# Two stacked cross-attention layers on one core: the matmuls that place the row maxima run three or four schedule steps behind their split, and the maxima end two or three steps earlier

### What is the reference?

```python
q, k_t, v_t = heads(x @ W_q), heads(text @ W_k), heads(text @ W_v)      # 20 heads of 16
probs_t = softmax(einsum('bhsd,bhtd->bhst', q, k_t) * attn_scale)       # 512 queries x 1020 keys
text_out = einsum('bhst,bhtd->bhsd', probs_t, v_t)
attn_scores = einsum('bhsd,bhnd->bhsn', q, k_ip) * attn_scale           # 4 more keys
qsem = l2norm(einsum('bhst,bte->bhse', probs_t, text))                  # probabilities x context, 512 wide
fused = attn_scores + 0.5 * einsum('bhse,bne->bhsn', qsem, ip_n)
ip_out = einsum('bhsn,bhnd->bhsd', softmax(fused) * mask, v_ip)
x1 = (text_out + ip_out) @ W_out + b_out + x
```

### Which lines change?

The due step of the max_rows matmuls becomes a table by phase of the group: one step behind the split in the lead as before, three in the woven part, four in the tail. The margins of `MAX_SPAN` grow from 7 to 9 steps in the woven part and from 9 to 12 in the tail. The spans stay, and so do the first two groups, whose rows follow their split at once. No instruction is added or removed; only the order in the list changes.

```diff
-MAX_SPAN = {"lead": (8, 4), "woven": (12, 7), "tail": (8, 9)}
+MAX_SPAN = {"lead": (8, 4), "woven": (12, 9), "tail": (8, 12)}
+ROWS_BEHIND = {"lead": 1, "woven": 3, "tail": 4}
...
-    def maxima(g, rest=1):
+    def maxima(g):
...
         def neg_task():
             o.add("neg", g)
-            if rest:
-                urgent.append((now[0] + rest, rows_task))
+            if g < 2:
+                rows_task()
             else:
-                rows_task()
+                urgent.append((now[0] + ROWS_BEHIND[phase(start_of[g])], rows_task))
...
-    rest, top = first_v[5:], maxima(0, rest=0) + maxima(1, rest=0)
+    rest, top = first_v[5:], maxima(0) + maxima(1)
```

### What did one profiled run look like?

The page is one execution under the profiler, slowest core; times in us unless marked ns, Lnnn a source line. Parts: engine busy times, 40 slices in busy tenths (PEclk is TensorE's granted clock), DMA queues, the critical chain, the costliest instruction groups (busy, mean ns, idle before and its releaser), DMA issues.

```text
span 3763.9 us, 65090 instructions
## 1 busy us (share of the span) xinstructions
PE 3510.4 (93%) x24688; PEld 2923.8 (78%) x24688; DVE 2153.6 (57%) x5505; ACT 1690.4 (45%) x3724; POOL 1055.8 (28%) x889
## 2 busy tenths in 40 slices
PE   6999999999999999999998999999999999999877
PEld 3878878877777778778787787877888888888644
DVE  4444445556555565655655556555565655555777
ACT  0333323444443444444444344544444555455655
POOL 2111010333332222323332322233323222222344
PEclk8999999999999999999999999999999999999988
DMA  5428324235432224226542222423543222222131
GB/s 171 121 75 74 92 79 125 62 67 72 79 105 73 54 64 120 56 73 70 72 125 60 61 61 60 125 60 69 78 57 79 52 45 49 65 47 53 38 85 39
DMA packets 637727, 283.25 MB, mean 75 GB/s; under 512 B 462604, under 2 KB 592476, under 8 KB 637410
## 3 DMA queue, kind: packets, MB, share of 16 engines
q1 hardware_dynamic: 637416, 279.08, 35.0%
HBM read 199.96 MB, written 79.04 MB: 74 GB/s over the span
## 4 chain that ended last, share of the span: by engine, by line
PE 82%; DVE 12%; issue 2%; DMA 2%; ACT 1%; POOL 1%; SPq 0%; POOLq 0%; DVEq 0%; ACTq 0%
PE acc L883 8%; PE acc L890 8%; PE acc L885 7%; PE acc L886 7%; PE acc L891 7%; PE acc L884 6%; PE score L853 4%; PE spare L934 3%; PE score L934 3%; PE score L855 3%; PE av L921 3%; PE av L925 3%; PE score L971 2%; PE spare L971 2%; PE score L1007 2%
## 5 line engine op out<-in xcount | busy, mean ns | idle before, releaser
L1076 ACT ACTIVATE prob<-score 128x512 f32<-128x512 f32 x1219 | 730.3, 599 | 1773.2 <-PE score L855 1771.1
L1380 POOL TENSOR_TENSOR prob_lo<-prob,prob_hi 128x512 fp32r<-128x512 f32 x593 | 772.7, 1304 | 1655.3 <-ACT prob_hi L1079 1655.1
L883 PE MATMUL acc<-tok_v,prob_hi 128*128 128x300 f32 x2240 | 929.9, 415 | 1.2 <-POOL tok_lo L1409 0.7
L885 PE MATMUL acc<-tok_lo,prob_hi 128*128 128x256 f32 (+1 forms) x2560 | 763.2, 298 | 0.6 <-POOL tok_lo L1409 0.6
L890 PE MATMUL acc<-tok_v,prob_lo 128*128 128x278 f32 (+1 forms) x2560 | 750.8, 293 | 8.5 <-DVE prob_lo L1141 8.5
L1079 ACT ACTIVATE prob_hi<-score 128x512 fp32r<-128x512 f32 x1219 | 725.4, 595 | 0.0
L886 PE MATMUL acc<-tok_lo,prob_hi 128*128 128x256 f32 (+1 forms) x2560 | 722.4, 282 | 0.0
L891 PE MATMUL acc<-tok_v,prob_lo 128*128 128x256 f32 (+1 forms) x2560 | 721.4, 282 | 0.0
L884 PE MATMUL acc<-tok_v,prob_hi 128*128 128x256 f32 x2240 | 631.9, 282 | 0.0
L1141 DVE TENSOR_TENSOR prob_lo<-prob,prob_hi 128x512 fp32r<-128x512 f32 x687 | 497.3, 724 | 93.1 <-ACT prob_hi L1079 91.9
L885 PEld LDWEIGHTS acc<-tok_lo,prob_hi 128*128 128x128 f32 (+1 forms) x2560 | 489.2, 191 | 9.3 <-issue 7.5
(11 more groups left out here) (265 smaller groups left out, 5090.8 us busy)
## 6 DMA issues: line engine op xcount, KB each, us to landing
k_ring<-k_scr SPq DMA_DIRECT2D x160, 384.0 KB
tok_v<-v_scr SPq DMA_DIRECT2D x160, 176.0 KB, 3.3
v_ring<-v_scr SPq DMA_DIRECT2D x160, 148.5 KB, 3.4
ctx_t<-in_ctxT SPq DMA_DIRECT2D x8, 2048.0 KB, 10.1
q_ring<-q_scr SPq DMA_DIRECT2D x160, 96.0 KB
v_scr<-v_stage SPq DMA_DIRECT2D x32, 440.0 KB, 2.5
k_scr<-part_bf SPq DMA_DIRECT2D x32, 384.0 KB, 2.5
v_scr<-v_stage SPq DMA_DIRECT2D x36, 330.0 KB, 9.3
```

What stands on the lines that cost most here:

```text
L883: e.matmul(out_a[:, 0:SEG + VCOLS], p_hi, tok_v[0:kk, c, seg, v_lo:v_lo + SEG + VCOLS], start=first, stop=False)
L885: e.matmul(out_a[:, t0:t0 + SEG], p_hi, tok_lo[0:kk, c, seg * SEG:(seg + 1) * SEG], start=False, stop=False)
L1076: e.activation(prob[:, es, :], bank_s[:, :], ACT.Exp, scale=SCALE)
L1380: e.tensor_tensor(prob_lo[:, ps, :], prob[:, es, :], prob_hi.bitcast(F32)[:, ps, :], ALU.subtract).then_inc(s_low[1], 1)
```

### How long did it take before?

| | before |
|---|---|
| time, median of 3 | 3769.2 us (3766.31 to 3769.49) |
| time of the profiled execution | 3765.7 us |
| its span | 3763.9 us |
| mean granted TensorE clock | 0.977 |
| TensorE matmul busy | 3510.4 us (93%) |
| VectorE busy | 2153.6 us (57%) |
| ScalarE busy | 1690.4 us (45%) |
| GpSimd busy | 1055.8 us (28%) |
| TensorE share of the chain that ended last | 82% |
| VectorE share of that chain | 12% |

### What was expected?

TensorE was taken to set the pace in the woven part (busy 942.75 of 1000 us), VectorE to be busier in the tail. Gains of 57 + 13 = 70 us gave 3769 - 70 = 3699 us, range 3665 to 3738.

### What happened to the run time?

Run time went down by 1.7%.

| | before | after |
|---|---|---|
| time, median of 4 | 3768.3 us (3766.3 to 3769.5) | 3704.6 us (3702.5 to 3705.2) |
| ratio | 1 | 0.983 [0.9813, 0.9847] |
| span of the profiled execution | 3763.9 us | 3703.4 us |
| lead, to the first second-layer product | 662.2 us | 662.6 us |
| woven stretch, to the first score in `acc1` | 2857.5 us | 2800.7 us |

The account below looks back on a forecast made before the run.

Parts of the forecast that it names:

- The main cause: Woven part: TensorE, in list order, stands still 70.9 us for VectorE's unfinished split, plus 5.9 us for a late reduction.
- The size in the woven stretch: Woven part: 57 of 77 us of waits gained, the rest turning into waits for other evictions through banks and VectorE's queue.
- The step that named the lever: Woven part: two more steps of nearly 3 us between split and rows cover its waits, none there over 2.9 us.
- The step on the margin itself: Margin grows by the same two steps, so rows still come as far ahead of the first score matmul as before.
- The tail: Tail: 38.1 us of such waits, a third (13 us) gained; VectorE is busier there, so TensorE gives part back.

### Why was the prediction right, and which of its steps was not?

**The main cause.** TensorE walks its list in order, and at 61 of the 129 woven groups it stood still until VectorE had finished the split of the maxima: 72.5 us in the woven stretch before, 84.3 us with a reduction ahead of it, and 5.9 us after. With the order of before kept and only this wait taken away (the matmuls read the parts of the group before, from a second buffer), the kernel took 3712.3 us, ratio 0.9843 [0.9825, 0.9862], against 0.983 [0.9813, 0.9847] for the change. Taking the wait away on top of the earlier maxima gave 0.9792, where independent gains would multiply to 0.967. Removing the wait alone brought the idle time of the woven stretch to 99.8 us, and the whole change to 98.8, from 143.3. Of the two parts of the change, the earlier maxima brought this about: alone they left 7.2 us of the wait and took 3706.5 us.

**The size in the woven stretch: right, and partly by luck.** The forecast was that 57 of 77 us would be kept there, and the rest come back as waits for banks and for VectorE's queue. The stretch became 56.8 us shorter, but by other terms. The waits that went were 78 us (the forecast counted one of two waits of 5.9 us on a late reduction). What came back was nearly twice the 20 us forecast: maxima matmuls waited 63 us for banks, 25 before. So idle time fell by 44.5 us. The other 12.3 us are matmul time, for which the forecast had no term; TensorE's clock stood at its lower level for 58.0 us of the stretch instead of 75.1, which is worth about 8.5 us of it (an estimate: half of the difference, since the lower level is half the higher).

**The step that named the lever: wrong.** The forecast was that the two extra steps between split and rows cover the waits, and that the margin only keeps the rows as far ahead of the score as before. With the rows three steps behind and the margins of before, the two steps did cover the waits on the split, of which none was left, but the kernel took 3760.2 us, ratio 0.9966. With the larger margins alone and the rows one step behind, it took 3706.5 us, ratio 0.9825, which can't be told from the whole change. The earlier maxima move the split to places in the list where due work comes between it and the rows, and where VectorE gets it done sooner: in only 15 of the 129 woven groups did the rows still start within 0.3 us of the end of the split, where 61 had before. The later rows remove the last of these waits (7.2 us in the woven stretch), and that bought nothing that can be measured.

**The step on the margin itself: right, and more than a detail.** Without the larger margin the rows came so near to their score that TensorE waited for VectorE's copy of them: 48 times, 58.7 us, which ate most of the 72.5 us saved. The margin counts steps of chunks, but scores are issued about two steps ahead of their chunk, so four steps are one or none; 50 of 129 groups had their rows in the same step as the score.

**The tail: mis-sized, by its border and by its size.** The forecast counted 38 us of waits from 3400 us on and kept 13. The tail begins only near 3519 us; it became 4.1 us shorter. Its idle TensorE time fell by 7.0 us, and its matmul time rose by 2.9 us at a granted clock of 0.84 instead of 0.85. The reasoning, that TensorE gives back in the tail what it gains because VectorE is as late, fits the rows: the 36.5 us of waits on the split all went, and TensorE waits 17 us there for VectorE's low parts, where it waited 2 us. With the tail's part undone the tail had 68.6 us of idle time, about that of before (69.5), so that part is worth 6 to 7 us of idle time; its worth in total time is not settled (ratio 0.9861 [0.9827, 0.9895], its tail at a lower granted clock, 0.79 against 0.84).

**What the returned waits are.** They are not due to long reductions of the maxima: with each reduction over a quarter of its columns, VectorE had 386 us less to do in the woven stretch, and maxima matmuls still waited 48 us for banks. That kernel took 3638.3 us, and its tail was 32.4 us shorter, more than its woven stretch (28 us). Which of VectorE's other work holds the banks was not tried.

### What carries over to other kernels?

An engine's wait in an in-order list can be cured from either end, by asking later or by having the answer earlier; before moving the consumer, look at what comes behind it, since here the consumer moved late only handed its wait to the next one (72.5 us of one wait became 58.7 us of another). Measure distances in a list in work between the two instructions, not in nominal steps: one "step behind" was anything from 0 to 5 us of real time, and "four steps ahead" was none or one. To tell whether a wait is worth its idle time, keep the order and feed the waiting instruction from a second buffer with older data.

### What did the runs show of the hardware?

The split is a chain of operations on 4 or 8 elements for each partition, and its first cast to bf16 took 0.19 us in 87 of the 129 woven groups before, but 1.20 us in the mean in the other 42. All 42 slow casts end within 0.06 us of the end of a GpSimd operation; so do all 11 slow subtractions behind them (1.23 us, otherwise 0.17). The timeline of one, before:

```profile
1503.28 0.68 POOL L1386 TENSOR_TENSOR part_r<-part_f,part_bf 128x256 f32<-128x256 f32 x1 [5.45 <-DVE part_bf L1152]
...
1503.30 0.69 DVE L1259 CAST row_parts<-neg_max 128x4 bf16<-128x4 f32 x1
...
1503.91 1.28 POOL L1380 TENSOR_TENSOR prob_lo<-prob,prob_hi 128x512 fp32r<-128x512 f32 x1
...
1504.03 1.19 DVE L1261 TENSOR_TENSOR max_r<-neg_max,row_parts 128x4 f32<-128x4 f32 x1
...
1505.46 0.18 DVE L1265 TENSOR_TENSOR row_parts<-max_r,row_parts 128x4 bf16<-128x4 f32 x1
...
1505.69 0.32 PE L945 MATMUL spare<-ident_bf,row_parts 128*99 128x128 bf16 x2 [0.78 <-DVE row_parts L1265]
```

The cast ends at 1503.99, GpSimd's first operation at 1503.96; the subtraction ends at 1505.22, GpSimd's second at 1505.19. VectorE's operation lasts until GpSimd's is over, and TensorE, idle for 0.78 us, waits behind both. The Trainium skill, Trainium Architecture — The Big Picture, section What this means for kernel authors, calls the port pair that the two engines share "an exclusive lock (not a bandwidth split)"; the trace agrees, since a subtraction that otherwise takes 0.17 us is held to the end of a GpSimd operation of 1.28 us. A held operation can also be passed over: 8 of the 42 slow casts started just after one GpSimd operation had, and ended only with the second one right behind it, after 1.92 to 2.38 us. After the change 21 of 130 casts and 8 subtractions were slow, and the split, from the start of its cast to its end, took 0.85 us at its third quartile instead of 1.83. So part of what the earlier maxima did, 53 slow operations against 29, was to move the split out of GpSimd's way. Before, 35.0 of the 72.5 us of waits on the split fell on the 47 groups with a slow operation in their split, and 37.4 us on the other 82; with the earlier maxima alone, all 7.2 us that were left fell on such groups. With the order of before and the second buffer for the split parts, again 53 operations were slow, and the gain was there, so they cost time through the wait on the split and hardly otherwise. How much of the change's gain is due to them was not separated.

TensorE's clock fell behind its waits. In the woven stretch before, it went to its lower level (1.2 GHz) 17 times, for 75.1 us in all, each time during or shortly after a standstill of TensorE; six of these falls came within 0.8 us of the end of a wait on the split. After the change there were 16 falls and 58.0 us, behind other waits of TensorE.
